# A head that prepares weights on ScalarE over four PSUM banks, and a tail that starts its output tiles from partial sums

**Profile.** The page is one execution under the profiler, slowest core; times in us unless marked ns, Lnnn a source line. Parts: engine busy times, 40 slices in busy tenths (PEclk is TensorE's granted clock), DMA queues, the critical chain, the costliest instruction groups (busy, mean ns, idle before and its releaser), DMA issues. The chain is left out here.

```text
span 2469.2 us, 45016 instructions
## 1 busy us (share of the span) xinstructions
PE 2262.4 (92%) x17416; PEld 818.8 (33%) x17416; DVE 2031.2 (82%) x2780; ACT 2147.2 (87%) x2022; POOL 90.6 (4%) x75
## 2 busy tenths in 40 slices
PE   4889999999999999999999999999999999977774
PEld 1433333333333333333333333333333333322221
DVE  7778888888888888888888888888888888876662
ACT  2249999999999999999999999999999999999990
POOL 1000000000000000000000000000000000000000
PEclk8999999999999999999999999999999999999997
DMA  3551342533545443354534435454333544343314
GB/s 131 135 161 49 107 107 78 137 109 108 141 124 141 110 118 105 112 141 124 141 92 134 112 107 141 124 141 121 108 105 112 141 116 133 103 119 89 89 41 125
DMA packets 357000, 285.82 MB, mean 116 GB/s; under 512 B 81296, under 2 KB 296464, under 8 KB 356784
## 3 DMA queue, kind: packets, MB, share of 16 engines
q1 hardware_dynamic: 356784, 282.91, 41.4%
HBM read 160.30 MB, written 121.63 MB: 114 GB/s over the span
## 5 line engine op out<-in xcount | busy, mean ns | idle before, releaser
L414 ACT ACTIVATE root<-pU 128x1024 f32<-128x1024 f32 x1024 | 1030.9, 1028 | 52.5 <-PE pU L189 44.0
L418 ACT ACTIVATE root<-root 128x2048 f32<-128x2048 f32 x512 | 983.8, 1922 | 40.7 <-DVE root L651 40.0
L651 DVE TENSOR_SCALAR root<-root 128x2048 f32<-128x2048 f32 x512 | 625.0, 1221 | 105.1 <-ACT root L414 104.8
L189 PE MATMUL pU<-QS,KS 100*128 100x512 f16 x2048 | 615.5, 382 | 70.9 <-ACT root L414 64.8
L656 DVE TENSOR_TENSOR root<-root 128x2048 f32<-128x2048 f32 x256 | 585.6, 2288 | 46.9 <-PE pO L199 27.5
L199 PE MATMUL pO<-root,VX 128*32 128x512 f32 x4096 | 547.6, 604 | 51.0 <-ACT o_s L424 48.6
L189 PEld LDWEIGHTS pU<-QS,KS 100*128 100x128 f16 x2048 | 145.4, 97 | 603.9 <-ACT root L414 291.9
L213 PE MATMUL pZ<-root,ones 128*32 128x512 f32 x2048 | 269.8, 593 | 1.0 <-DVE root L656 1.0
L257 PE MATMUL pM<-Wqh,xT 128*128 128x512 f16 x512 | 174.5, 385 | 5.3 <-DVE feat_ql L610 5.3
L257 PE MATMUL pM<-Wvh,xT 128*128 128x512 f16 x512 | 173.4, 382 | 2.6 <-ACT qk L439 2.6
L257 PE MATMUL pM<-Wkh,xT 128*128 128x512 f16 x512 | 171.8, 379 | 0.0
(11 more groups left out here) (106 smaller groups left out, 2144.9 us busy)
## 6 DMA issues: line engine op xcount, KB each, us to landing
v_d<-v_o SPq DMA_DIRECT2D x64, 264.0 KB, 2.1
k_d<-kx SPq DMA_DIRECT2D x64, 264.0 KB, 2.2
KT<-k_d SPq DMA_DIRECT2D x64, 264.0 KB
VX<-v_d SPq DMA_DIRECT2D x64, 264.0 KB
xt<-in_x SPq DMA_DIRECT2D x32, 512.0 KB, 4.2
res_d<-f_o SPq DMA_DIRECT2D x64, 256.0 KB, 3.8
QS<-qh_d SPq DMA_DIRECT2D x128, 128.0 KB
KS<-kh_d SPq DMA_DIRECT2D x128, 128.0 KB
```

Source lines behind the costliest of these rows:

```text
L189: mm = pe.matmul(pU[:, col:col + HALF], KS[i][:, h, j * P:(j + 1) * P], QS[i][:, h, half * HALF:(half + 1) * HALF], start=True, stop=True)
L414: act.activation(root[:, q % RING, cols], pU[:, cols], ACT.Square).then_inc(squared, 1)
L418: act.activation(root[:, q % RING, :], root[:, q % RING, :], ACT.Sqrt).then_inc(rooted, 1)
L651: v.tensor_scalar(root[:, q % RING, :], root[:, q % RING, :], CS * CS, CS * CS, ALU.max, ALU.subtract).then_inc(clamped, 1)
```

**Timings so far.**

| | before |
|---|---|
| time, median of 3 runs | 2472.44 us (2471.17 to 2472.47) |
| profiled execution: its own time, its span | 2470.88 us, 2469.2 us |
| TensorE busy | 2262.4 us, 92% |
| VectorE busy | 2031.2 us, 82% |
| ScalarE busy | 2147.2 us, 87% |
| GpSimd busy | 90.6 us, 4% |

**Task.**

```python
xn = layernorm(x)                                   # (8, 1024, 512)
q, k, v = heads(xn @ Wq.T), heads(xn @ Wk.T), heads(xn @ Wv.T)   # 16 heads of 32
diff_sq = max(|q|^2 + |k|^2 - 2 q.k, 0)
denom = max((1 - |q|^2) * (1 - |k|^2), 1e-06)
cosh_arg = max(1 + 2 * diff_sq / denom, 1)
attn = softmax(-arccosh(cosh_arg))
w = int4(kernel)                                    # scale = max|kernel| / 7
out = x + (attn @ v) @ Wo.T + (xn @ w + bias + (xn @ a) @ b)
```

**Patch.** Tail: the second half of the last batch has its shares made head group by head group. Three of the four groups of output tiles 60 to 63 are divided inside the last period, and TensorE starts these tiles with nine of their twelve matmuls, in four banks that stay open; for the last group, the sums of ones are spread over a head's 32 rows by a matmul with the broadcast linear part, VectorE inverts them where they lie in PSUM and multiplies, and the remaining three matmuls of each tile close it. Tiles 56 to 59 have second buffers for their shares, in space that weights held, and the residual rows are loaded ahead. Head: ScalarE sums magnitudes of the query, key and linear weights in place of VectorE's search of the largest element (the scale then aims at 2^14 in place of 16), it makes the high parts of the transposed tiles, and the first eight tiles rotate over four banks (a fifth for one product) with three buffers for the transposed tile; the quantised weight is prepared between the first tiles, and the projections with it run one tile late. The output weight is prepared in periods 1 to 3 of the loop, and the second stack of features is loaded there too. The diff is cut to its core.

```diff
...
+        xts = sb("xts", [P, 6, DM])
+        xt = [xts[:, 2 * i:2 * i + 2, :] for i in range(3)]
...
-        xT = [sb(f"xT{i}", [P, 2, KC, P], F16) for i in range(2)]
+        xT = [sb(f"xT{i}", [P, 2, KC, P], F16) for i in range(3)]
...
+        banks = pM + [pO, pZ, pU[:, 0:HALF]]
+        W32 = {k: root[:, i, :].rearrange("p (c n) -> p c n", c=KC) for i, k in enumerate("qkvf")}
+        W32["o"] = shares[:, :, :, :].rearrange("p s c n -> p (s c n)").rearrange("p (c n) -> p c n", c=KC)
+        tmp, magnitudes = (root[:, i, :].rearrange("p (c n) -> p c n", c=KC) for i in (4, 5))
...
+        raw2, rzb2 = (by_chunk(halves("q", i).bitcast(F32)) for i in range(2))
+        ah2, al2 = (by_chunk(halves("k", 1)[:, i * KC * 2 * P:(i + 1) * KC * 2 * P]) for i in range(2))
+        ah3, al3 = W["v"]
+        raw3, rzb3 = xts[:, 0:KC - 1, :], xts[:, KC - 1:2 * KC - 2, :]
+        res_last = [xn[:, :], sqr[:, :], f_o[:, :], qk[:, 0, :], qk[:, 1, :], halves("k", 0).bitcast(F32)[:, 0:DM]]
+        LAST = (56, 57, 60, 61, 62, 63, 58, 59)
...
+                elif j == JC - 1:
+                    pe.wait_ge(kv_spread, 1)
+                    for h in range(G4):
+                        mm = pe.matmul(pZ[h * HD:(h + 1) * HD, :], kv1[:, h, :], QS[p // 2 % 2][:, h, HALF:N], start=False, stop=True)
...
+            by_rows = [(c, a, b) for c in range(KC) for a, b in ((0, 0), (0, 1), (1, 0))]
+            first_tile = [(c, a, 0) for c in range(KC) for a in range(2)] + [(c, 0, 1) for c in range(KC)]
...
+                if p == PERIODS - 1:
+                    if k == 10:
+                        pe.wait_ge(kv_taken, PERIODS // 2)
+                        pe.wait_ge(ratios, 1)
+                    if k == 12:
+                        pe.wait_ge(taken["o"], o + 1)
+                    if k in (10, 11):
+                        output_last(60, pM[1], 5 * k - 50, 4 * k - 35)
+                    if k in (12, 13):
+                        output_last(61, pM[0], 5 * k - 60, 4 * k - 43)
...
-                b = n % 2
+                u = 7 * n
                 pe.wait_ge(x_split, n + 1)
                 if n == 0:
+                    pe.wait_ge(w_high, 1)
+                    product(banks[0], lambda c: xT[0][:, 0, c, :], lambda c: xT[0][:, 1, c, :], W["q"], 0, 8, first_tile)
                     pe.wait_ge(w_low, 1)
+                    mm = product(banks[0], lambda c: xT[0][:, 0, c, :], lambda c: xT[0][:, 1, c, :], W["q"], 8, 12, first_tile)
+                    mm.then_inc(made["q"], 1)
                 else:
-                    pe.wait_ge(feat_split[0], n)
-                project(n, "q", b, 0, 12)
+                    project(n, "q", u % 4, 0, 12)
                 if n == 0:
                     pe.wait_ge(w_low, 2)
                 else:
+                    pe.wait_ge(taken["v"], n)
+                project(n, "k", (u + 1) % 4, 0, 12)
+                if n == 2:
+                    pe.wait_ge(taken["q"], n + 1)
+                    project(n, "v", (u + 4) % 4, 0, 12)
+                    pe.wait_ge(w_low, 4)
+                    project(0, "f", 4, 0, 12)
+                if n >= 2:
+                    pe.wait_ge(feat_split[0], n)
+                    project(n - 1, "f", (u + 2) % 4, 0, 12)
+                if n:
                     pe.wait_ge(feat_split[1], n)
-                project(n, "k", 1 - b, 0, 12)
-                pe.wait_ge(taken["q"], n + 1)
-                transpose_x(n + 1, b)
+                else:
+                    pe.wait_ge(x_split, 1)
+                transpose_x(n + 1, (u + 3) % 4)
                 if n == 0:
                     pe.wait_ge(w_low, 3)
+                if n != 2:
+                    pe.wait_ge(taken["q"], n + 1)
+                    project(n, "v", (u + 4) % 4, 0, 12)
                 pe.wait_ge(taken["k"], n + 1)
-                project(n, "v", 1 - b, 0, 12)
-                if n == 0:
-                    pe.wait_ge(w_low, 4)
-                pe.wait_ge(x_split, n + 2)
-                project(n, "f", b, 0, 12)
-                pe.wait_ge(taken["v"], n + 1)
-                transpose_feat(n, 0, 1 - b)
-                pe.wait_ge(taken["f"], n + 1)
-                transpose_feat(n, 1, b)
-            pe.wait_ge(w_low, 5)
-            for s in range(16 * PERIODS + 8):
+                transpose_feat(n, 0, (u + 5) % 4)
+                if n >= 2:
+                    pe.wait_ge(taken["f"], n)
+                transpose_feat(n, 1, (u + 6) % 4)
+            pe.wait_ge(x_split, LEAD + 1)
+            project(LEAD - 1, "f", 0, 0, 12)
...
+            pe.wait_ge(squared, 2 * QUADS - 1)
+            pe.wait_ge(divided, NT // 2 - 3)
+            output_last(56, pU[:, 0:HALF], 0, 12)
+            sum_v(QUADS - 2)
+            sum_one(QUADS - 3)
+            pe.wait_ge(squared, 2 * QUADS)
+            output_last(62, pU[:, 2 * HALF:3 * HALF], 0, 9)
+            sum_one(QUADS - 1)
+            sum_v(QUADS - 1)
+            output_last(57, pU[:, HALF:2 * HALF], 0, 12)
+            output_last(63, pU[:, 3 * HALF:4 * HALF], 0, 9)
+            pe.wait_ge(ratios, 2)
+            output_last(60, pM[1], 9, 12)
+            output_last(61, pM[0], 9, 12)
+            output_last(62, pU[:, 2 * HALF:3 * HALF], 9, 12)
+            output_last(63, pU[:, 3 * HALF:4 * HALF], 9, 12)
+            pe.wait_ge(ratios, 3)
+            pe.wait_ge(taken["o"], LAST[0] + 1)
+            output_last(58, pU[:, 0:HALF], 0, 12)
+            pe.wait_ge(taken["o"], LAST[0] + 2)
+            output_last(59, pU[:, HALF:2 * HALF], 0, 12)
...
+            def sum_w(k, col):
+                if k == "f":
+                    act.wait_ge(folded, 1)
+                else:
+                    act.wait_ge(w_loaded[k], 16)
+                if k != "q":
+                    act.wait_ge(summed_w["q" if k == "k" else "k"], 1)
+                act.activation(magnitudes, W32[k], ACT.Abs, accum_out=top[:, col:col + 1]).then_inc(summed_w[k], 1)
...
+            def high_x(n, b):
+                act.wait_ge(xT_made, n + 1)
+                if n >= 3:
+                    act.wait_ge(made["f"], n - 2)
+                act.copy(xT[n % 3][:, 0, :, :], banks[b][:, :].rearrange("p (c n) -> p c n", c=KC)).then_inc(x_high, 1)
...
+                if p == 2 and k == 8:
+                    high(3, "o", 4)
...
-            deviation(1)
+            sum_w("q", 0)
+            sum_w("k", 1)
             high(0, "q", 0)
+            high_x(0, 3)
             high(1, "k", 1)
             high(2, "v", 2)
-            high(4, "f", 3)
+            deviation(1)
             for n in range(LEAD):
-                take_qk(n, 0, n % 2)
-                take_qk(n, 1, 1 - n % 2)
-                if n == 0:
-                    high(3, "o", 4)
-                take_v(n, 1 - n % 2)
+                u = 7 * n
+                take_qk(n, 0, u % 4)
+                take_qk(n, 1, (u + 1) % 4)
+                if n == 2:
+                    take_v(n, (u + 4) % 4)
+                high_x(n + 1, (u + 3) % 4)
+                if n == 1:
+                    sum_w("f", 4)
+                if n != 2:
+                    take_v(n, (u + 4) % 4)
+                if n == 1:
+                    high(4, "f", 3)
+                high_feat(n, 0, (u + 5) % 4)
+                high_feat(n, 1, (u + 6) % 4)
...
+            def low_x(n, b):
+                v.wait_ge(x_high, n + 1)
+                v.tensor_tensor(xT[n % 3][:, 1, :, :], banks[b][:, :].rearrange("p (c n) -> p c n", c=KC), xT[n % 3][:, 0, :, :],
+                                ALU.subtract).then_inc(x_split, 1)
...
+            def divide_three():
+                v.wait_ge(raw3_loaded, 5 * 16)
+                v.wait_ge(made["v"], NT)
+                ratio(raw3, rzb3, ah3[:, 0:KC - 1, :], al3[:, 0:KC - 1, :]).then_inc(ratios, 1)
+            def divide_last():
+                v.wait_ge(summed_up, PERIODS * JC)
+                v.wait_ge(dve.sem, dve.up(v.reciprocal(z_s[:, :], pZ[:, :])))
+                v.wait_ge(v_summed, PERIODS * JC)
+                v.wait_ge(att_stored, 32 * (PERIODS - 1))
+                ratio_of = o_s[:, :]
+                v.wait_ge(dve.sem, dve.up(v.tensor_tensor(ratio_of, pO[:, :], z_s[:, :], ALU.mult)))
+                v.wait_ge(dve.sem, dve.up(v.tensor_copy(ah3[:, KC - 1, :], ratio_of)))
+                v.tensor_tensor(al3[:, KC - 1, :], ratio_of, ah3[:, KC - 1, :], ALU.subtract).then_inc(ratios, 1)
+            def divide_two():
+                v.wait_ge(raw2_loaded, 5 * 16)
+                v.wait_ge(made["k"], NT)
+                ratio(raw2, rzb2, ah2, al2).then_inc(ratios, 1)
...
+                if p == 1 and k == 9:
+                    largest_of("o", 3)
+                if p == 2 and k == 7:
+                    scale_of(3, 6, W_TOP)
+                    v.tensor_tensor(scale[:, IVO:IVO + 1], scale[:, IV:IV + 1], scale[:, IO:IO + 1], ALU.mult)
+                if p == 3 and k == 9:
+                    low(3, "o", 4)
...
+                if p == PERIODS - 2 and k == 10:
```

(149 more changed lines are left out.)

230 lines of the change are left out of this document (126 added, 104 removed).

**Outcome.** New time over old: 0.9842, so faster.

| | before | after |
|---|---|---|
| time, median | 2472.45 us (4 runs, 2471.17 to 2472.82) | 2432.86 us (4 runs, 2431.75 to 2434.88) |
| ratio, 95% interval | | 0.9842 (0.9825 to 0.9859) |
| span of the profiled execution | 2469.2 us | 2430.1 us |

The kernel became 39.6 us faster; the spans differ by 39.1 us. Four instants cut the span into pieces: ScalarE's first take of a query product, the first square of the loop, the end of the last root, and the end of the last output's addition.

The account below looks back on a forecast made before the run. The loop, bound by ScalarE, was to stay almost as it is, with the change acting at the two ends: 2472.4 - 20 (head) - 22 (tail) + 4 (output weight) = about 2434 us, range 2422 to 2446 us.

Parts of the forecast that it names:

- Head: Up to the loop's first square: begins about 20 us earlier, near 143 us, from an earlier start and shorter tiles.
- The first query take: Head, ScalarE's first take of a query product: near 31 us in place of 46.97, 16 us earlier.
- What the earlier start was worth: Head: start 16 us earlier, but the quantisation comes back as some 9 us between the first tiles.
- The pitch of a tile: Head's eight tiles: 14.6 us each falls to about 13, the floor four banks can reach; some 12 us saved.
- Tail: Last root to last output's addition: 51.8 us falls to about 27, saving 25; 13.5 us after it stay.
- The inversion of a full bank: Tail, work left over: 3 us, scaled up from 0.55 us for 64 columns.
- The wait of 5.38 us: Tail before the change: a wait for the divisors on their way back, among the waits in the 51.8 us.
- What the loop gave back: Loop: output weight prepared there costs about 4 us; VectorE's divisions in the last period, ahead of its clamps, 2 or 3.
- The way to the other side: Loop: displaced VectorE and TensorE order lengthens all 64 periods by 0.9 us, 58 us, ending near 2492; slower given 0.03.

**Why the prediction was right.**

The main cause of the 39.6 us is two separate savings at the two ends of the program. With the new head alone the span shrank by 17.5 us, with the new tail alone by 20.9 us, together 38.4 of the 39.1 us between the two profiled spans. In the head the larger part is that TensorE no longer waits for the engines that read out its banks (7.2 us in four tiles before, nothing after). In the tail, matmuls made ahead are 7.5 us of the gain; the rest, by the traces, is that divisions and loads of the last eight output tiles no longer follow one another through one buffer and DRAM, which no run undid. The forecast of 2434 us (measured: 2432.86) was right in this mechanism, and its number profited from errors that cancel: head and tail gained about 7 us more than it said, and the loop lost about 6 more.

- **Head, forecast 20 us earlier, measured 24.6** (the loop's first square from 162.81 to 138.21 us). The 20 are 16 for an earlier start, less 9 paid back, and 12 for a shorter tile. With the linear layer's weight put back ahead of the first tile, on the same engines and banks, three parts of it can be told apart: the first query take still came 5.6 us earlier than before (41.31 for 46.88 us), the eight tiles from there to the first square took 14.2 us less (101.7 for 115.9), and preparing that weight between the tiles gave the last 4.8.
- **The first query take, forecast near 31 us, measured 25.25.** The forecast named the weights and searches that no longer stand ahead of it, and did not add them up. The rows do: the value weight's high part, the last before the take, starts at 21.15 us where it started at 32.94. Of these 11.8 us, 4.4 are the query weight's scale (its high part starts at 14.14 for 18.56). Before, VectorE's search ended at 11.63 us and the scale was worked out only at 17.80, by program order: VectorE first searched the key weight (to 14.35), waited for the second input load (1.78 us, to 16.12) and took its moments. After the change the sum on ScalarE ends at 11.58 and VectorE reads the reduced scale at 12.06. The other 7.4 us lie between the query's and the value's scale, where VectorE now has less to do.
- **What the earlier start was worth.** Forecast: 16 us earlier, some 9 paid back. With the linear layer's weight put back ahead of the first tile, the first take moved 16.1 us and the first square only 4.8, so 11.3 us were paid back.
- **The pitch of a tile, forecast 13 us as the floor, measured 12.09.** TensorE's work for four tiles is 48.9 us before and 48.3 after; the stretch was 56.14 and is 48.35 us. The floor was set too high for two reasons: the 14.6 us a tile were divided from the first take on, and the first tile is slower than the others (14.04 between tiles 3 and 7); and the busy share of 0.896 came from a rounder stretch than these tiles, where it is 0.871. It takes both parts of the change to reach the new pitch: with two banks it was 16.3 us, the first square was back at 162.33 us and the time was 2458.1 us; with the casts back on VectorE it was 13.5 us and 2441.7 us. The forecast credited the four banks alone.
- **Tail, forecast 25 us shorter, measured 27.1** (51.8 to 24.7 us between the last root and the last addition). The forecast listed about 27 us of work that stays; 24.7 stayed. The inversion of a full bank was put at 3 us, scaled up from 0.55 us for 64 columns (by columns alone that would be 4.4), and took 3.36. The wait of 5.38 us that the forecast named as divisors on their way back did not follow from the last sums: it is the load for tiles 58 and 59, whose divisors lay in DRAM before the last root, and its transfers were issued only from 2411.83 us on, after the pair before had freed the one buffer for shares at 2409.36. With the partial sums taken away, all twelve matmuls of tiles 60 to 63 behind the last shares, the tail took 32.2 us, so they are 7.5 us of the gain. The other 20 us were read from the two traces only (from the copy of the last sums of ones to the first finished shares made with them 28.1 us before, from the inversion on 5.3 us after). Neither the inversion in PSUM nor the second buffers and early loads were undone on the chip, so their shares are not known.
- **What the loop gave back: the worst step.** Forecast: 4 us for the output weight and 2 or 3 for VectorE's divisions in the last period. Measured: 5.7 us in the periods in which the output weight is prepared, and 7.1 us in the last two. The 5.7 are ScalarE's own 2.0 us and 3.2 us more of its waits for VectorE's clamps; with the old head, which prepares this weight before the loop, the same periods took as long as before. In the last period ScalarE, which sets the loop's pace, waited 3.8 us for clamps that stand behind the divisions on VectorE, and 1.5 us for distances that stand behind the early output matmuls on TensorE, a term that the forecast did not have; before, it did not wait there. With the new tail on the old head ScalarE waited for the same two things, 2.6 and 1.5 us, so it is the tail's own price; without the partial sums the second wait fell to 0.3 us. Another 1.5 us are not the tail's doing: TensorE's granted clock lay at the lower level for some 3 us at the start of the last period but one, and ScalarE waited for its distances. With the new head and the old tail the same wait of 1.5 us stood one period later, and the kernel before has such a stretch some 120 us ahead of its 62nd copy of a period's sums. Why the clock falls in one period and not in the next stays open.
- **The way to the other side** was that a new order makes all 64 periods longer. It did not happen: from the fourth to the 62nd copy of a period's sums, both kernels take 2042 us.

**What to carry to other kernels.**

At the ends of a program any engine's wait can be on the path, so price the head and the tail from their own rows: find which engine has work for the whole stretch (here TensorE, 48.3 us in four tiles), and compare the pitch with that floor; the gap is what more banks and another engine's help can give. An early start is worth only what is not paid back later, so follow it to the next instant that both versions share. Work that is moved into a loop costs what it holds up ahead of the pace-setting engine's next input, whatever the mean idle time of the engine that does it: here a division of 4.5 us held ScalarE up for 1.4 us, and one of 3.2 us, just ahead of the last root, for 2.2.

**What the runs showed of the hardware.**

A small cast on VectorE took seven times as long while GpSimd ran an addition. In the tiles of the new head (timeline after, GpSimd and VectorE):

```profile
85.88 1.26 POOL L971 TENSOR_TENSOR xts<-xts,bias_b 128x512 f32<-128x512 f32 x1 [10.83 <-DVE xn L673]
85.91 1.26 DVE L726 CAST aug<-aq 128x32 f16<-128x32 f32 x1
```

The same cast, with GpSimd idle, in tile 0:

```profile
35.89 0.18 DVE L726 CAST aug<-aq 128x32 f16<-128x32 f32 x1
```

The cast starts 0.03 us after GpSimd's addition and ends 0.03 us after it. The Trainium skill ("SBUF — State Buffer", section Who interferes with whom) says that copies and casts on VectorE can take a port pair that GpSimd shares, and that the later of the two blocks fully; the trace agrees, with 1.26 against 0.18 us. It cost nothing here, since TensorE set the pitch.

TensorE's clock still falls in the new tail. Between tile 63 and tile 58 TensorE waited 4.00 us for the last division, and the matmuls that follow start 0.43 us apart until about 2413, then 0.216 us apart again: the granted clock is 0.50 from 2408.2 to 2413.2 and 1.00 from 2413.5 on, its levels of 1.2 and 2.4 GHz. At the lower level some eleven of 24 matmuls cost 0.21 us more each, about 2.4 us, at the very end of the path. VectorE divides for tiles 58 and 59 after its additions for 60 to 63; the other order was not tried.
